# Moving value evictions, query squares and the softmax reciprocal between engines in an attention and feed-forward kernel

## The diff under test

Four things change. The second half of the value projection is copied from PSUM by VectorE alone; before, ScalarE and VectorE took turns. The reciprocal of the sums moves out of `release` into `invert`, four units later, with the spread behind it, and GpSimd's scaling comes four units later too. All query squares but the first query tile's are made by GpSimd in place of VectorE. The guards of queries 4 to 7, which belong to the third and fourth query tiles, move from the end of the projections into the output projection and the feed-forward of the first query tile, with squares in a buffer of their own (`SQG`). `KGAP` and `PACE` hold the values that stood in the code before.

```diff
+KGAP = 2.0
+PACE = (3.0, 3.0, 3.0, 3.0)
...
-    first += weave(items[3], {1: [("n", "q", 3)], 2: [("nd", NQD)], 5: [("sq", "q", 4)],
-                              7: [("n", "q", 4), ("sq", "q", 5)]})
-    first += [("gap", 2.0), ("n", "q", 5), ("ch", NQD), ("nd", NQD + 1),
-              ("gap", 6.0), ("sq", "q", 6), ("gap", 2.0), ("n", "q", 6), ("sq", "q", 7),
-              ("gap", 2.0), ("n", "q", 7), ("ch", NQD + 1), ("nd", NQD + 2), ("ffn",)]
+    first += weave(items[3], {2: [("n", "q", 3)], 3: [("nd", NQD)], 7: [("ch", NQD)]})
+    first += [("ffn",)]
...
+        jobs += [("t", j, ch) for ch in range(NCH)] + [("td", j)]
+        jobs += [("gap", KGAP * gaps)]
+        jobs += [("k", j, dm) for dm in range(NCH)]
         if j == 0:
-            jobs.append(("ch", NQD + 2))
-        jobs += [("t", j, ch) for ch in range(NCH)] + [("td", j)]
-        jobs += [("gap", 2.0 * gaps)]
-        jobs += [("k", j, dm) for dm in range(NCH)]
+            jobs = weave(jobs, {3: [("sq", "q", 4)], 7: [("n", "q", 4), ("sq", "q", 5)],
+                                14: [("n", "q", 5), ("nd", NQD + 1)], 
+                                22: [("sq", "q", 6)], 24: [("n", "q", 6), ("sq", "q", 7), ("ch", NQD + 1)],
+                                26: [("n", "q", 7), ("nd", NQD + 2)], 28: [("ch", NQD + 2)]})
...
+    SQG = [A(f"SQG{i}", [128, 512], BF16, offset=192576 + 1024 * i) for i in range(4)]
...
+        def squares(job):
+
+            return SQG if job[1] == "q" and job[2] >= 4 else SQ
...
                 elif kind == "ffn":
-                    y.wait_ge(e_nm, INDEX[("n", "q", 7)] + 1)
+                    y.wait_ge(e_nm, INDEX[("n", "q", 3)] + 1)
...
+                elif kind == "sq" and job[1] == "q":
+                    _, what, n = job
+                    g.wait_ge(e_nm, INDEX[job])
+                    if n >= 4:
+                        wait_rows(g, NI - 1)
+                    for q, tile in enumerate(squared(g, what, n)):
+                        ins = g.tensor_tensor(out=squares(job)[q][:], in0=tile, in1=tile,
+                                              op=ALU.mult)
+                    ins.then_inc(e_sq, 1)
...
-                if u % NTC == 4 and u >= NTC:
+                if u % NTC == 8 and u >= NTC:
                     scale(u // NTC - 1)
...
-                elif kind == "v" and job[1] % 2 == 0:
+                elif kind == "v" and job[1] % 2 == 0 and job[2] == 0:
...
-                elif kind == "v" and job[1] % 2 == 1:
+                elif kind == "v" and (job[1] % 2 == 1 or job[2] == 1):
...
-                elif kind == "sq" and job not in ACT_SQUARES:
+                elif kind == "sq" and job not in ACT_SQUARES and job[1] != "q":
...
                 v.tensor_copy(out=RCP[:], in_=PSL[:, 0:256]).then_inc(f_lc, 1)
+
+            def invert(blk):
                 v.wait_ge(f_lc, blk + 1)
                 v.reciprocal(out=RCP[:], in_=RCP[:]).then_inc(f_rc, 1)
...
                     release(u // NTC - 1)
+                if u % NTC == 4 and u > NTC:
+                    invert(u // NTC - 1)
                 for job in AT_GROUP[u + 2]:
                     on(job)
-                if u % NTC == 0 and u > 0:
+                if u % NTC == 4 and u > NTC:
                     spread(u // NTC - 1)
```

More of the change, by code:

```diff
@@ L171, in _rate @@
         return 1.0
-    return 3.0 if job[0] in ("v", "e", "o", "n") else 3.0
+    if job[0] in ("wo", "k", "r", "w"):
+        return PACE[job[1]]
+    return 3.0
 def _advance(now, job):
@@ L993, in dve_program @@
                     release(u // NTC - 1)
+                if u % NTC == 4 and u > NTC:
+                    invert(u // NTC - 1)
                 for job in AT_GROUP[u + 2]:
                     on(job)
-                if u % NTC == 0 and u > 0:
+                if u % NTC == 4 and u > NTC:
                     spread(u // NTC - 1)
             release(NBLK - 1)
+            invert(NBLK - 1)
             spread(NBLK - 1)
@@ L1024, in wait_read @@
                 elif kind == "v":
-                    n = 8 * job[2] + job[1] // 2 + 1
-                    if job[1] % 2 == 0:
-                        t.wait_ge(v_eva, n)
+                    _, tt, h = job
+                    if h == 1:
+                        t.wait_ge(v_evd, 8 + tt + 1)
+                    elif tt % 2 == 0:
+                        t.wait_ge(v_eva, tt // 2 + 1)
                     else:
-                        t.wait_ge(v_evd, n)
+                        t.wait_ge(v_evd, tt // 2 + 1)
                 elif kind == "e":
@@ L1136, in work @@
                     for q in range(2 if job[1] == "q0" else 4):
-                        ins = t.matmul(out[32 * q:32 * q + 32, :], ONES32[:], SQ[q][:],
+                        ins = t.matmul(out[32 * q:32 * q + 32, :], ONES32[:], squares(job)[q][:],
                                        start=True, stop=True, tile_position=(0, 32 * q))
@@ L1233, in pv @@
                 elif blk == NPR // 2 and kc == 0:
-                    t.wait_ge(v_eva, 16)
-                    t.wait_ge(v_evd, 16)
+                    t.wait_ge(v_evd, 24)
                 t.wait_ge(f_exp, u + 1)
```

## The computation

```python
xn = layernorm(x) * gamma
q, k, v = heads(xn @ Wq), heads(xn @ Wk), heads(xn @ Wv)
q = rotary(q) / 8;  k = rotary(k)
kt = einsum('bhnd,hde->bhne', k, W_bilinear)
attn = softmax(einsum('bhid,bhjd->bhij', q, kt))
x = layernorm(x + (attn @ v) @ Wo)
# feed-forward; x_prev is x shifted by one position
xr = mu_r * x + (1 - mu_r) * x_prev
xk = mu_k * x + (1 - mu_k) * x_prev
out = sigmoid(xr @ W_r.T) * (square(relu(xk @ W_k.T)) @ W_v.T)
x = layernorm(x + out)
```

## The kernel as it stood

| | before |
|---|---|
| median of 3 runs | 989.38 us |
| lowest and highest | 981.70 and 1039.43 us |
| span of the profiled execution | 977.3 us |
| spans of its 8 cores | 973.2 to 977.3 us |
| TensorE busy | 853.4 us (87%) |
| ScalarE busy | 651.4 us (67%) |
| VectorE busy | 536.6 us (55%) |
| GpSimd busy | 295.6 us (30%) |

### One profiled run, no edit

The page is one execution under the profiler, slowest core; times in us unless marked ns, Lnnn a source line. Parts: engine busy times, 40 slices in busy tenths (PEclk is TensorE's granted clock), DMA queues, the critical chain, the costliest instruction groups (busy, mean ns, idle before and its releaser), DMA issues.

```text
span 977.3 us, 22251 instructions; the slowest of 8 cores (973.2 to 977.3 us)
## 1 busy us (share of the span) xinstructions
PE 853.4 (87%) x7296; PEld 359.1 (37%) x7296; DVE 536.6 (55%) x1006; ACT 651.4 (67%) x695; POOL 295.6 (30%) x383
## 2 busy tenths in 40 slices
PE   3889999899998957978999897899989789996794
PEld 2563333233443312433444343334433334432341
DVE  3654556333456563577545467744447773457743
ACT  3551333567876758797888989788888968881212
POOL 5333555200253331143311213430122433122422
PEclk9878888789999988999999999999999999999798
DMA  8892110000032314460315553040575408267102
GB/s 224 280 209 36 33 35 14 13 1 3 7 63 53 76 27 92 101 115 2 65 24 95 145 132 65 1 87 7 104 162 120 89 1 150 55 135 155 26 2 86
DMA packets 24915, 75.46 MB, mean 77 GB/s; under 512 B 5352, under 2 KB 10856, under 8 KB 20072
## 3 DMA queue, kind: packets, MB, share of 16 engines
q0 software_dynamic: 9536, 48.50, 26.8%
q1 hardware_dynamic: 15272, 25.54, 8.4%
HBM read 101.55 MB, written 8.39 MB: 112 GB/s over the span
## 4 chain that ended last, share of the span: by engine, by line
PE 67%; issue 10%; DVE 10%; ACT 8%; POOL 3%; DMA 1%; SPq 1%; DVEq 0%; ACTq 0%; POOLq 0%
PE psO L1242 10%; PE psA L1218 6%; ACT PB L738 6%; PE psB L1218 5%; PE psG L1176 5%; PE psL L1252 4%; PE psF L1188 4%; PE psG L1115 3%; PE psF L1115 3%; PE psF L1097 2%; PE psB L1115 2%; PE psG L1065 2%; PE psF L1065 2%; PE psF L1165 2%; PE psA L1115 2%
## 5 line engine op out<-in xcount | busy, mean ns | idle before, releaser
L738 ACT ACTIVATE PB<-psA,CVEC 128x1024 bf16<-128x1024 f32 x256 | 287.9, 1125 | 133.5 <-PE psA L1218 128.9
L738 ACT ACTIVATE PB<-psB,CVEC 128x1024 bf16<-128x1024 f32 x256 | 286.8, 1120 | 0.0
L1242 PE MATMUL psO<-PB,VT 128*32 128x512 bf16 x2048 | 141.5, 392 | 1.4 <-DVE OST L968 0.6
L1218 PE MATMUL psB<-QT,KTT 64*128 64x512 bf16 x512 | 101.2, 388 | 32.7 <-ACT PB L738 32.0
L571 POOL TENSOR_TENSOR EO<-TROT,TROT 128x512 bf16<-128x512 f32 x64 | 79.9, 1268 | 114.3 <-DVE TROT L836 107.9
L642 POOL TENSOR_TENSOR QT<-OST,RSP 128x512 bf16<-128x512 f32 x31 | 43.0, 1387 | 235.2 <-DVE RSP L979 225.5
L1218 PE MATMUL psA<-QT,KTT 64*128 64x512 bf16 x512 | 102.2, 395 | 10.3 <-ACT PB L738 8.1
L1252 PE MATMUL psL<-PB,ONES 128*32 128x256 bf16 x2048 | 82.7, 278 | 0.0
L979 DVE COPY RSP<-RCP 32x256 f32<-32x256 f32 x256 | 75.4, 294 | 8.3
L1252 PEld LDWEIGHTS psL<-PB,ONES 128*32 128x32 bf16 x2048 | 56.1, 99 | 33.0 <-issue 3.4
L1242 PEld LDWEIGHTS psO<-PB,VT 128*32 128x32 bf16 x2048 | 43.8, 96 | 64.4 <-issue 41.4
(11 more groups left out here) (273 smaller groups left out, 1237.8 us busy)
## 6 DMA issues: line engine op xcount, KB each, us to landing
XTL<-xres POOLq DMA_DIRECT2D x16, 512.0 KB, 14.3
XRES<-xres SPq DMA_DIRECT2D x32, 256.0 KB, 4.6
out<-Y SPq DMA_DIRECT2D x16, 512.0 KB, 2.7
WF<-wr POOLq DMA_DIRECT2D x7, 1024.0 KB, 10.3
WF<-wvf POOLq DMA_DIRECT2D x7, 1024.0 KB, 9.6
WF<-wkf POOLq DMA_DIRECT2D x6, 1024.0 KB, 13.2
WF<-wo POOLq DMA_DIRECT2D x6, 1024.0 KB, 15.4
TAB<-tab SPq DMA_DIRECT2D x4, 1024.0 KB, 12.4
```

The source lines that it names most:

```text
L738: s.activation(out=PB[u % (2 * NPV)][:], in_=SBANK[u % 2][:], func=AF.Exp, scale=f32(0.125), bias=CVEC[:, blk:blk + 1]).then_inc(f_exp, 1)
L1218: ins = t.matmul(SBANK[u % 2][:, 512 * hh:512 * hh + 512], KTT[64 * hh:64 * hh + 64, 2048 * pr + 128 * kc:2048 * pr + 128 * kc + 128], QT[ ...
L1242: t.matmul(PSO[32 * q:32 * q + 32, :], VT[:, lo:lo + 32], PB[u % (2 * NPV)][:, 512 * (q // 2):512 * (q // 2) + 512], start=(kc == 0), stop ...
```

## Expected

Between about 200 and 450 us TensorE was taken as the limit while other work is woven in. Gains of 9 less costs of 3 gave 6 us, so 983 us from 989 us, range 972 to 996 us.

## Measured

Faster: a run takes 1.2% less time than it did.

| | before | after |
|---|---|---|
| median | 985.54 us (4 runs) | 969.09 us (4 runs) |
| lowest and highest | 979.97 and 1039.43 us | 967.89 and 970.43 us |
| ratio of after to before | | 0.988, interval 0.9851 to 0.9908 |
| span of the profiled execution | 977.3 us | 966.8 us |

The change makes the kernel faster by 1.2%, some 12 us. A fourth run of before brought its median from 989.4 to 985.5 us.

What follows compares the result with a forecast made beforehand.

Steps and rivals of the forecast that it cites:

- 6 us back: End of the projections: TensorE stood 5.1 us for squares, ScalarE lost 6.6 us of exponentials; moved guards and later reciprocal regain 6.
- 3 us from the value copies on VectorE: Value projection: TensorE waited 3.9 us for ScalarE's copies; on VectorE they no longer stand behind exponentials, 3 us gained.
- 3 us of costs in the feed-forward: Four reductions move into the TensorE-limited feed-forward, about 0.6 us each, 2 us; GpSimd's dearer squares, 1 us.
- GpSimd holds up the key projections: The pair of GpSimd square sets inside the key projections can hold TensorE up, counted as 1 us of cost.
- The later reciprocal removes no wait of TensorE that shows: At the other block ends, the reciprocal made later was expected to end no visible TensorE wait; no gain counted.
- The way to the other side: GpSimd's queue: six square sets each delay rotations or relu squares 4.2 us, 25 us lost, about 1005 us; slower chance 0.07.

## Afterwards

### Why the prediction was right in direction and half the size

The forecast was a small gain, within 2%, from 989 to 983 us. The change gave 1.2%, some 12 us, so the direction and the bound of 2% were right, and the 6 us forecast were half of what came. Taken on the 989.4 us that were known then, the ratio of 0.988 gives 977.5 us, inside the range of 972 to 996 us; the median of 969.1 us itself lies just below it. The total owes something to luck: by stretches the gains were 22.4 us where 9 us were counted, and the costs 9.3 us where 3 us were.

**The main cause of the measured outcome.** The gain comes from moving the guards of queries 4 to 7 (squares on one engine, then their reduction on TensorE) away from the end of the projections. With that move alone the kernel took 0.9923 of its time, and the 28 attention units there fell from 43.1 to 29.3 us; with the full change they took 29.6 us. The guards had not cost this by their work. When they were kept ahead of the feed-forward but spread, so that each reduction came four units or more after its squares, the same units took 31.5 us, and everything from unit 48 on took 709.7 us, against 710.7 us with the full change. What had cost the time were two standstills of TensorE, which takes its jobs in the order of the list, while the exponentials ran dry. In the first it waited 1.6 and 3.0 us for rotary products that VectorE made only behind a spread and a set of squares, and in part behind GpSimd's sum of the products before; in the second it stood 5.1 us at a reduction whose squares were still behind VectorE's block-end work.

**"6 us back" from guards and reciprocal: the mis-sized term.** It measured 13.5 us. The prediction saw one stall, the 5.1 us for squares. There was an earlier one, a few units before, in which TensorE did 0.40 us of work in 4.8 us; units 104 to 108 fell from 11.8 to 5.3 us. And behind the stalls the granted clock was 0.88, 0.74, 0.70 and 0.80, a mix of the levels of 2.4 and 1.2 GHz, while it was 1.00 throughout these units after the change, on the same core as the other rows. With about the same number of matmuls (308 and 307) TensorE was busy 28.68 us in these units before, at a clock of 0.84, and 23.18 us with the guards spread, at 1.00. So 5.5 of the 11.8 us by which that kernel was shorter there are busy time that goes with the clock, and the other 6.3 us are idle time. The prediction had counted ScalarE's lost time around one stall only, and gave the clock no term, though the row it cited has 0.76 for it. The Trainium skill, on its page "TensorE: Matmul & The Clock Gate", section "HAM oscillation — how this bites in real kernels", says that idle gaps of TensorE put it back to the half clock so that the work behind them starts slow. The trace agrees: the clock was 1.00 in the first standstill and 0.88 behind it, and the two kernels without the standstills had 1.00 in these units on all eight cores.

**3 us from the value copies on VectorE: right.** With them alone on VectorE the kernel took 0.997 of its time (2.9 us), and units 0 to 48 took 67.7 us against 70.8 to 71.0 us without.

**3 us of costs in the feed-forward (four reductions at 0.6 us, and 1 us for GpSimd's squares): too low, and partly for another reason.** The first feed-forward tile, units 140 to 288, rose from 194.3 to 200.3 us, and to 200.2 us with the move alone. The reductions themselves are a small part: one took 0.40 us in the trace of after, so by an estimate the four are 1.6 us (the 0.6 us had been read at the low clock). The rise sits in two places, 3.0 us in units 140 to 216 and 3.1 us in units 252 to 264. In the second the jobs slipped into a block end: units 260 to 264 went from 4.1 to 7.5 us (6.6 us with the move alone), and there TensorE waited 2.7 us for VectorE's copy of psO, which stood behind two layer-norm operations. What beyond the reductions makes up the first was not isolated. That GpSimd holds up the key projections was not seen: no wait of TensorE for GpSimd's squares stands in the trace of after, and the full change with the squares back on VectorE took as long (709.8 and 710.7 us from unit 48 on).

**"The later reciprocal removes no wait of TensorE that shows": wrong.** With it alone units 288 to 448 took 207.1 us, against 211.9 to 215.3 us with the early one, as the feed-forward input was mixed sooner at two block ends (against the kernel before, 3.8 us less at units 316 to 320 and 2.2 us less at 444 to 448). It cost nearly as much before that, 85.8 us in units 48 to 104 against 79.0 to 80.6 us, so that alone it came out at 0.999. Within the full change that cost was 2.3 us, and the gain later 5.5 us. The prediction had put both at nothing. Why the cost is larger alone was not isolated.

**The way to the other side**, 25 us lost as GpSimd's squares delay everything behind them, was real in mechanism but not in size. With only the engine changed and the guards left where they were, TensorE waited 6.2 us for them and the kernel took 1.0043 of its time, 4 us more. With the move no such wait was left.

Sum of the measured terms: 13.5 (units 104 to 132) + 3.4 (0 to 48) + 5.5 (288 to 448) - 6.0 (140 to 288) - 2.3 (48 to 104) - 1.0 (the rest) = 13 us, of 975 us.

### What to carry to other kernels

Where each engine takes its jobs in the order of one list, the distance between a producer and its consumer can matter more than their length. Put a small reduction well behind its inputs (four attention units were enough here), and look at what else the producer's engine does just before (here a block end's reciprocal and spread, 4.2 us). That step alone was worth as much here as the full change with its four parts. Judge a stall by the units it delays and the clock behind it, not by the wait alone: two stalls with waits of 5.1, 3.0 and 1.6 us for VectorE cost 13.5 us here. A part that measures 0.999 alone, as the later reciprocal did, can hold terms of 5 and 7 us with opposite signs, so read it stretch by stretch.

### What the runs showed of the hardware

VectorE's small copies take longer beside GpSimd's work. The spread copies (32 x 256 f32) of after had a mean of 0.286 us where no operation of GpSimd on two tensors overlapped them (227 copies) and 0.669 us where one did (29 copies, up to 1.356 us); in before it was 0.285 us and 0.418 us (238 and 18 copies). In before, the squares (128 x 512 bf16) took 0.417 us alone and 0.957 us under overlap (4 of 34, up to 1.495 us). So the four squares of each of the two standstills took 2.5 us and not 1.42 us. The reciprocal, 1.745 us in after, took as long either way. One such spread in after, eight copies at 313 us, with GpSimd's rotary sum beside it:

```profile
313.03 4.53 DVE L1001 COPY RSP<-RCP 32x256 f32<-32x256 f32 x8
```

```profile
313.25 2.56 POOL L582 TENSOR_TENSOR EO<-TROT,TROT 128x512 bf16<-128x512 f32 x2 [4.82 <-DVE TROT L856]
```

The usual length of the eight is 2.5 us. The Trainium skill, on its page "SBUF — State Buffer", section "Who interferes with whom", says that VectorE's copies, when they run in a two-port mode, contend with GpSimd for a shared pair of ports, that the first to issue holds the pair for its whole instruction while the other is blocked, and that VectorE's operations with two SBUF inputs contend with a GpSimd instruction that reads SBUF. The copies and the squares agree with it; in which mode the copies ran, no row shows.

The granted clock of the start differed between executions. In before and after its mean was 0.80 and 0.79 from 50 to 170 us, and it kept low until about 206 us, while TensorE was busy 118.45 and 117.87 of the 120 us. In the execution with the guards moved alone it was 0.97 and the start took 12 us less, with 109.14 us busy:

```profile
50.00:170.00 120.00, 109.14 (x548) 49.73 (x548) 73.91 (x117) 48.51 (x83) 61.11 (x66) 0.97 0.38 72
```

The kernel before itself took 961 to 965 us on the two chips of the experiments where its clock was high from the start, and 980.3 us in one execution on one of them in which all eight cores had a mean clock of 0.93 or 0.94. Nor need the cores of one die agree: in one execution of the full change with VectorE's squares, the same stretch had 0.79 to 0.80 on two cores of each die and 0.96 to 0.97 on the other two. So two times should be set beside each other here only with the same clock at the start, and best from one chip.
